# A decoder layer's software pipeline: keys behind the convolution's rows, dt products and the upper weighted sum at the period's end

### What is the reference?

```
# mixer: inner = 1024
h  = rmsnorm(x) ; xp = bitlinear(h, W_in)
xc = depthwise_conv1d(xp, 4 taps)
dt = clip(softplus(bitlinear(xc, W_dt)))
b_t, c_t = split(clip(bitlinear(xc, W_x), -5, 5))
alpha = exp(clip(dt * A)) ; prefix = cumprod(alpha)
y  = silu(prefix * cumsum(dt * b_t / prefix_shift) * tanh(c_t))
x  = layernorm(x + x + bitlinear(y, W_out))
# weighted average over the past: keys x, values ctx (RWKV's wkv)
x  = layernorm(x + wkv(time_decay, time_first, k=x, v=ctx))
# feed-forward: hidden 2048, then a 4-bit rounding with one scale for the whole tensor
f  = ternary(gelu(ternary(x, W1) + b1), W2) + b2
x  = layernorm(x + round4(f))
```

### Which lines change?

The instructions stay the same; their order in the lists of four engines changes, and two waits with it. `keys(b)` moves behind the convolution's rows of b+2: TensorE's `keys` now waits for their reader (`rb_done`), `average_back` no longer does, and `conv_tokens` waits for the mixer's readers (`out_read`) instead of the key exponentials (`ek_done`). The dt products of b+2 stand at the end of period b, behind the keys, instead of at the start of period b+1, with the feed-forward's last part between their halves; on VectorE their output stands between the lower and the upper weighted sum. Feed-forward steps 1 to 7 stand behind `mixer_out`, with the convolution's transposes between them; VectorE and ScalarE follow that order.

```diff
@@ -481,13 +481,13 @@
                 mixer_rsqrt(0)
 
             def body(b):
+                at(mixed_rsqrt, b - 1)
                 at(x_scaled, b + 2)
-                at(mixed_rsqrt, b - 1)
+                at(mixer_rsqrt, b)
                 at(hidden_low, b - 1, 0)
                 at(hidden_low, b - 1, 1)
                 at(hidden_low, b - 1, 2)
                 at(hidden_low, b - 1, 3)
-                at(mixer_rsqrt, b)
                 at(hidden_low, b - 1, 4)
                 at(hidden_low, b - 1, 5)
                 at(hidden_low, b - 1, 6)
@@ -767,7 +767,6 @@
                 tanh(1)
                 conv_tap(2, 0)
                 conv_tap(2, 1)
-                keys(0)
                 silu(1, 0)
                 silu(1, 1)
                 conv_rounded(2, 0)
@@ -775,43 +774,44 @@
                 conv_channels(2, 0)
                 conv_channels(2, 1)
                 row_scales(2)
+                keys(0)
                 denominator(0)
 
             def body(b):
-                at(x_squares, b + 2)
                 at(softplus_exp, b + 1, 0)
                 at(softplus_exp, b + 1, 1)
+                at(x_squares, b + 2)
                 at(softplus_log, b + 1, 0)
                 at(softplus_log, b + 1, 1)
+                at(alpha, b + 1, 0)
                 at(y_rounded, b, 0)
-                at(alpha, b + 1, 0)
                 at(x2_high, b - 1)
                 at(alpha, b + 1, 1)
                 at(y_rounded, b, 1)
-                at(gelu, b - 1, 0)
                 at(y_channels, b, 0)
                 at(x_transposed, b + 2)
-                at(gelu, b - 1, 1)
+                at(sum_abs, b + 1, 0)
                 at(y_channels, b, 1)
-                at(sum_abs, b + 1, 0)
-                at(gelu, b - 1, 2)
+                at(gelu, b - 1, 0)
                 at(sum_abs, b + 1, 1)
-                at(tanh, b + 1)
-                at(gelu, b - 1, 3)
                 at(conv_tap, b + 2, 0)
                 at(conv_tap, b + 2, 1)
+                at(tanh, b + 1)
+                at(gelu, b - 1, 1)
+                at(gelu, b - 1, 2)
+                at(gelu, b - 1, 3)
                 at(gelu, b - 1, 4)
+                at(conv_rounded, b + 2, 0)
                 at(gelu, b - 1, 5)
+                at(conv_rounded, b + 2, 1)
                 at(gelu, b - 1, 6)
+                at(conv_channels, b + 2, 0)
                 at(gelu, b - 1, 7)
-                at(keys, b)
-                at(conv_rounded, b + 2, 0)
                 at(silu, b + 1, 0)
                 at(silu, b + 1, 1)
-                at(conv_rounded, b + 2, 1)
-                at(conv_channels, b + 2, 0)
                 at(conv_channels, b + 2, 1)
                 at(row_scales, b + 2)
+                at(keys, b)
                 at(denominator, b)
 
             run(act, prologue, body)
@@ -1235,27 +1235,27 @@
                 mixer_norm(0)
                 conv(2, 1)
                 conv_scales(2, 0)
+                conv_scales(2, 1)
                 values(0)
-                conv_scales(2, 1)
                 wkv_below(0)
                 wkv_above(0)
+                product_out(2, DT_OUT, 0)
+                product_out(2, DT_OUT, 1)
 
             def body(b):
-                at(x_maximum, b + 2)
-                at(product_out, b + 1, DT_OUT, 0)
-                at(product_out, b + 1, DT_OUT, 1)
                 at(average, b - 1)
                 at(product_out, b + 1, B_OUT, 0)
                 at(mixed, b - 1)
+                at(product_out, b + 1, B_OUT, 1)
+                at(mixed_norm, b - 1)
                 at(y_scales, b, 0)
-                at(mixed_norm, b - 1)
+                at(x_maximum, b + 2)
                 at(ffn_out, b - 2)
-                at(product_out, b + 1, B_OUT, 1)
                 at(x2_low, b - 1)
-                at(x_quantised, b + 2)
-                at(y_scales, b, 1)
                 at(decay, b + 1, 0)
                 at(dt_b, b + 1, 0)
+                at(y_scales, b, 1)
+                at(x_quantised, b + 2)
                 at(recurrence, b + 1, 0)
                 at(product_out, b + 1, C_OUT, 0)
                 at(decay, b + 1, 1)
@@ -1263,22 +1263,24 @@
                 at(recurrence, b + 1, 1)
                 at(largest, b + 1, 0)
                 at(product_out, b + 1, C_OUT, 1)
+                at(projected, b + 2)
                 at(prefix, b + 1, 0)
+                at(mixer_out, b)
                 at(finite, b + 1, 0)
-                at(projected, b + 2)
+                at(mixer_norm, b)
+                at(conv, b + 2, 0)
+                at(conv, b + 2, 1)
                 at(largest, b + 1, 1)
+                at(conv_scales, b + 2, 0)
                 at(prefix, b + 1, 1)
+                at(conv_scales, b + 2, 1)
                 at(finite, b + 1, 1)
-                at(mixer_out, b)
-                at(conv, b + 2, 0)
-                at(mixer_norm, b)
-                at(conv, b + 2, 1)
                 at(state, b + 1, 0)
-                at(conv_scales, b + 2, 0)
                 at(state, b + 1, 1)
                 at(values, b)
                 at(wkv_below, b)
-                at(conv_scales, b + 2, 1)
+                at(product_out, b + 2, DT_OUT, 0)
+                at(product_out, b + 2, DT_OUT, 1)
                 at(wkv_above, b)
 
             run(dve, prologue, body)
@@ -1382,7 +1384,7 @@
                 if i == 0:
                     wait(pe, r1_done, b)
                     if not isinstance(b, int) or b >= 2:
-                        wait(pe, ek_done, b - 2)
+                        wait(pe, out_read, b - 2)
                 else:
                     wait(pe, cf_done, b, 1)
                 for k in range(KI):
@@ -1463,6 +1465,8 @@
             def keys(b):
                 wait(pe, x1_done, b)
                 wait(pe, out_read, b)
+                if not isinstance(b, int) or b + 2 < B:
+                    wait(pe, rb_done, b + 2)
                 if isinstance(b, int) and b == 0:
                     pe.wait_ge(ffn_ready.sem, 1)
                 to_channels()
@@ -1471,8 +1475,6 @@
 
                 wait(pe, y0_done, b)
                 wait(pe, ek_done, b)
-                if not isinstance(b, int) or b + 2 < B:
-                    wait(pe, rb_done, b + 2)
                 for i in range(TT):
                     for m in range(KD):
                         last = t.transpose(two[:, i * D + m * P:i * D + (m + 1) * P], ekv[:, m, i * P:(i + 1) * P], ident[:])
@@ -1562,44 +1564,46 @@
                 products(1, C_OUT, 1)
                 projected(2)
                 mixer_out(0)
-                keys(0)
                 conv_tokens(2, 0)
                 conv_tokens(2, 1)
                 conv_channels(2, 0)
                 conv_channels(2, 1)
                 conv_rows(2)
+                keys(0)
+                products(2, DT_OUT, 0)
+                products(2, DT_OUT, 1)
 
             def body(b):
-                at(products, b + 1, DT_OUT, 0)
-                at(products, b + 1, DT_OUT, 1)
                 at(products, b + 1, B_OUT, 0)
                 at(average_back, b - 1)
+                at(products, b + 1, B_OUT, 1)
                 at(y_tokens, b, 0)
-                at(products, b + 1, B_OUT, 1)
+                at(products, b + 1, C_OUT, 0)
                 at(x2_transposed, b - 1)
                 at(y_tokens, b, 1)
-                at(products, b + 1, C_OUT, 0)
                 at(ffn, b - 1, 0)
                 at(y_channels, b, 0)
                 at(x_transposed, b + 2)
-                at(ffn, b - 1, 1)
                 at(y_channels, b, 1)
                 at(products, b + 1, C_OUT, 1)
+                at(projected, b + 2)
+                at(mixer_out, b)
+                at(ffn, b - 1, 1)
                 at(ffn, b - 1, 2)
-                at(projected, b + 2)
                 at(ffn, b - 1, 3)
-                at(mixer_out, b)
                 at(ffn, b - 1, 4)
+                at(conv_tokens, b + 2, 0)
                 at(ffn, b - 1, 5)
+                at(conv_tokens, b + 2, 1)
                 at(ffn, b - 1, 6)
+                at(conv_channels, b + 2, 0)
                 at(ffn, b - 1, 7)
-                at(keys, b)
-                at(conv_tokens, b + 2, 0)
-                at(ffn_last, b - 1)
-                at(conv_tokens, b + 2, 1)
-                at(conv_channels, b + 2, 0)
                 at(conv_channels, b + 2, 1)
                 at(conv_rows, b + 2)
+                at(keys, b)
+                at(products, b + 2, DT_OUT, 0)
+                at(ffn_last, b - 1)
+                at(products, b + 2, DT_OUT, 1)
 
             run(pe, prologue, body)
```

### Where does the old version spend its time?

The page is one execution under the profiler, slowest core; times in us unless marked ns, Lnnn a source line. Parts: engine busy times, 40 slices in busy tenths (PEclk is TensorE's granted clock), DMA queues, the critical chain, the costliest instruction groups (busy, mean ns, idle before and its releaser), DMA issues.

```text
span 1125.7 us, 12503 instructions
## 1 busy us (share of the span) xinstructions
PE 655.9 (58%) x4298; PEld 486.7 (43%) x4298; DVE 789.3 (70%) x1274; ACT 655.4 (58%) x917; POOL 141.0 (13%) x151
## 2 busy tenths in 40 slices
PE   0213442517347777787668677758775796593800
PEld 0112331316236644664555466536643673452500
DVE  1916799868886886987697767976797697416155
ACT  7767745385336675667556556656565666463533
POOL 1100000000010130013001201120011012030211
PEclk9955686568758996998789878987888898696955
DMA  9501422001002000200020002000100100203225
GB/s 362 218 0 59 185 74 75 1 0 57 0 0 76 1 1 1 94 1 1 0 95 1 1 0 93 0 0 4 71 0 0 50 27 1 75 1 126 80 103 195
DMA packets 18398, 59.88 MB, mean 53 GB/s; under 512 B 1712, under 2 KB 1712, under 8 KB 15280
## 3 DMA queue, kind: packets, MB, share of 16 engines
q1 hardware_dynamic: 18352, 59.29, 14.3%
HBM read 46.70 MB, written 12.58 MB: 53 GB/s over the span
## 4 chain that ended last, share of the span: by engine, by line
PE 33%; DVE 27%; ACT 20%; issue 17%; DMA 2%; POOL 1%; DVEq 0%; SPq 0%; ACTq 0%; POOLq 0%
PE big L1350 11%; PE hid L1496 8%; PE pair L1508 6%; ACT work L533 3%; PE two L1401 2%; DVE work L1059 2%; DVE work L1052 2%; ACT work L597 2%; DVE work L994 2%; ACT work L596 2%; DVE sm L974 1%; ACT work L712 1%; PE two L1430 1%; ACT work L608 1%; DVE work L882 1%
## 5 line engine op out<-in xcount | busy, mean ns | idle before, releaser
L1496 PE MATMUL hid<-work,w_late 128*128 128x256 f16 x1024 | 133.9, 289 | 14.7 <-ACT work L704 12.3
L1508 PE MATMUL pair<-w_late,work 128*128 128x512 f16 x512 | 129.5, 402 | 3.5 <-POOL work L459 3.5
L1350 PE MATMUL big<-work,w_x 128*128 128x256 bf16 x1024 | 126.3, 285 | 5.6 <-DVE work L994 5.6
L459 POOL TENSOR_TENSOR work<-work 128x512 f16<-128x512 f32 x64 | 85.7, 1340 | 344.2 <-ACT work L714 344.2
L1496 PEld LDWEIGHTS hid<-work,w_late 128*128 128x128 f16 x1024 | 105.0, 103 | 41.4 <-ACT work L704 15.3
L1350 PEld LDWEIGHTS big<-work,w_x 128*128 128x128 fp8e4 x1024 | 105.4, 103 | 22.3 <-issue 6.1
L994 DVE TENSOR_TENSOR work<-big,work 128x512 f32<-128x512 f32 x96 | 63.6, 684 | 66.8 <-PE big L1350 66.3
L704 ACT ACTIVATE work<-hid,pk,sc 128x256 f32<-128x256 f32 x128 | 67.7, 557 | 61.1 <-PE hid L1496 58.4
L1350 PE MATMUL big<-work,w_dt 128*128 128x256 bf16 x512 | 79.2, 333 | 2.6 <-issue 2.6
L712 ACT ACTIVATE work<-work,sc 128x512 f32<-128x512 f32 x64 | 46.2, 723 | 55.7 <-PE pair L1508 54.5
L1508 PEld LDWEIGHTS pair<-w_late,work 128*128 128x128 f16 x512 | 52.4, 103 | 60.4 <-issue 12.0
(11 more groups left out here) (183 smaller groups left out, 1482.3 us busy)
## 6 DMA issues: line engine op xcount, KB each, us to landing
work<-x SPq DMA_DIRECT2D x16, 512.0 KB, 5.4
work<-w SPq DMA_DIRECT2D x8, 1024.0 KB, 4.9
work<-wx SPq DMA_DIRECT2D x7, 1024.0 KB, 23.9
w_late<-wdt SPq DMA_DIRECT2D x4, 1024.0 KB, 13.8
work<-ctxt SPq DMA_DIRECT2D x8, 512.0 KB, 4.1
x_dram<-work SPq DMA_DIRECT2D x8, 512.0 KB, 3.1
y_dram<-work SPq DMA_DIRECT2D x16, 256.0 KB, 2.0
work<-x_dram SPq DMA_DIRECT2D x8, 512.0 KB, 5.9
```

Of the source, the lines that this page charges most:

```text
L459: g.tensor_tensor(hl[:, o], h[:, o], hh[:, o], ALU.subtract).then_inc(hl_done.sem, 1)
L1350: last = t.matmul(big[use % NB][:, j], w[:, k, n0 + j * P:n0 + (j + 1) * P], rhs[:, k], start=(k == 0), stop=(k == kn - 1))
L1496: last = t.matmul(hid[i][:], w1v[:, k, m * P:(m + 1) * P], part_[:, k], start=(k == 0 and n == 0), stop=(k == KD - 1 and n == 1))
L1508: last = t.matmul(pair[i][:], part_[:, o, i * P:(i + 1) * P], w2v[:, m], start=(m == 0 and n == 0), stop=(m == KH - 1 and n == 1))
```

### How long did it take before?

| | before |
|---|---|
| median of 3 runs | 1127.34 us |
| profiled execution, time | 1127.52 us |
| profiled execution, span | 1125.7 us |
| busy TensorE (matmul) | 655.9 us, 58% |
| busy VectorE | 789.3 us, 70% |
| busy ScalarE | 655.4 us, 58% |
| busy GpSimd | 141.0 us, 13% |
| chain that ended last | PE 33%, DVE 27%, ACT 20%, issue 17% |

### What was predicted before the run?

No engine alone was taken to bound the 109.2 us period (VectorE busy 83.4); the rest was handing over one two-bank PSUM area. 10 us less in each of five periods, near 48 in all, gave 1079 us, range 1035 to 1120.

### What happened to the run time?

Slower: a run takes 0.71% more time than it did.

The changed kernel takes 1137.32 us, the median of 5 runs (1134.34 to 1138.08), beside 1129.2 us for the kernel before (5 runs, 1126.48 to 1129.51). The ratio is 1.0071, with a 95% interval of 1.005 to 1.0091: slower by 0.7%. The profiled execution took 1138.08 us, its span is 1136.3 us.

A forecast was written before the change was run, and what follows sets the result against it.

The forecast's parts named there:

- the rounds of the convolution leave the period's end: Period's end: 20 us of convolution rounds move under feed-forward steps 4 to 7; keys-to-multiply stretch falls from 36 to about 26 us.
- the middle of the period comes out even: Middle of the period: cover lost around feed-forward steps 1 to 3 is offset by earlier products and projection; no net change.
- the lost cover: Middle of the period: feed-forward steps 1 to 3 now stand behind the mixer's product, so they cover less; taken as offset.
- the ends of the program change little: Start and end of the program: little change expected, no size given.
- the gain lies in five periods: Five periods with a convolution still ahead: 10 us gained in each, near 48 us in all.
- the convolution's handoffs could interleave badly with the gelu steps: ScalarE, feed-forward steps 1 to 7: each handoff waits a 3.5 us step; period gains 2 to 4 us, about 1140; slower 0.15.

### Why was the prediction wrong?

The prediction was 1079 us, from 10 us gained in each of five periods and nothing at the ends; measured were 1137.3 us against 1129.2. The main cause of the loss: one part of the change, the move of GpSimd's input multiply behind the second norm's rsqrt, put that 2.35 us multiply beside a VectorE clip, which grew from 0.69 to 2.77 us on the way to the second norm. With that one step put back the kernel took 1118.8 us, 18.5 us less. Two more costs came at the start (11.8 us) and at the drain (11.1 us): with all three put back it took 1099.2 us, 2.6% faster than the kernel before. The 20 us from there to the forecast are the gain of the periods, which was set too high: 10 us each were forecast, and with all three costs gone they gain 5.8 (538.9 us for the five before, 509.7 then).

- **That the rounds of the convolution leave the period's end: right.** The stretch from the end of feed-forward step 7 to the average's multiply was forecast to go from 36 to 26 us; it went to 28.0. Of that, 8.2 us lie ahead of the keys (6 were estimated) and 19.8 us behind.

- **That the middle of the period comes out even: wrong, and the largest miss inside the period.** From the average's closing copy to the end of step 7 the kernel before took 71.8 us, the changed one 76.5. With the multiply put back at the head of GpSimd's body it was 73.0 us (561.52 to 634.56). So the thought that earlier products pay for the lost cover was off by 1.2 us, and 3.5 us came from a thing that the prediction never looked at: the diff's GpSimd part, and what VectorE does at the moment when GpSimd's multiply starts. The multiply itself was in no sum, since it is the same instruction as before on an engine that is 13% busy.

- **That the multiply costs by its overlap, and not by what depends on it: shown for most of it.** With the real multiply put back, an idle multiply that nothing reads, tied to the moment of the clip, brought the kernel from 1118.8 to 1133.9 us: four of the five periods grew by 2.9 to 3.5 us, the one with the shortest meeting by 0.6. The same idle multiply at a moment when VectorE waits gave 1122.1 us, with the five periods together 1.0 us longer. So 11.8 of the 18.5 us are the overlap alone; for the rest that isn't shown. The Trainium skill, in "SBUF — State Buffer", section "SBUF: two separate sides", says that GpSimd shares one pair of SBUF ports with those VectorE instructions that run in a 2-port mode or have two SBUF inputs, as an exclusive lock: whichever starts first holds it for its whole instruction, and the other is blocked. The traces agree: the stretched clips end 0.5 to 0.6 us behind the end of the multiply that started ahead of them, whether they began 0.13 us behind its start (2.77 us long) or 1.13 us (1.31 us long). Which mode the clip runs in, no run shows.

- **That a longer clip costs its own 2.1 us, as was expected when the multiply was put back: too small.** The periods had lost 3.2 to 4.7 us. In the last two, about 1.3 us came on top through TensorE: it idled 3.33 us instead of 1.25 ahead of the transposes of the normed rows, and these took 1.97 us at a granted clock of 0.50 instead of 1.09 us at 1.00; the next transposes took 0.8 us more. With the idle multiply on the clip the same transposes again took 1.97 us behind 3.31 us of idleness, at 0.50. How the first three periods come to their loss isn't divided, and the loss doesn't always follow: in the kernel with the keys ahead of the rounds in the start-up, one period with a clip of 2.81 us was only 1.1 us longer than the same period without a longer clip.

- **That the ends of the program change little: wrong by 20 us.** The start-up grew by 10.3 us and the drain by 9.4 us. An order that hides the convolution's rounds under the feed-forward has nothing to hide them under before the first feed-forward has started, so there the keys and weighted sums stand in series behind the rounds (VectorE idle for 13.57 us ahead of the lower weighted sum, which starts 20 us later than before); with the keys ahead of the rounds in the start-up alone the kernel took 1125.5 us. In the drain there are no rounds left to hide, but the SiLU still stands ahead of the keys (3.3 us on the chain) and the feed-forward behind the mixer's product; with the last four bodies in the old order it took 1126.2 us. What the feed-forward's place costs there was not measured by itself.

- **That the gain lies in five periods: right in kind.** The five periods together went from 538.9 to 527.2 us, 2.3 us each, and with the overlap removed to 508.9, 6.0 us each, where 10 were forecast (five times 10 is 50; the prediction counted 48). In the third period the end then gained 8.2 us of the 10 (36.1 to 27.9) and the middle lost 1.2. And the first two periods, which took 105.6 and 105.8 us before and not the 109.2 that the forecast gave to all five, gained only 5.7 and 3.9.

- **That the convolution's handoffs could interleave badly with the gelu steps (the way to a slower kernel that the prediction named, about 1140 us): near in number, by luck.** It had the period grow by 2 to 4 us; the five periods became 2.3 us shorter each, and it was the two ends that grew, by 19.7 us together. Whether handoffs wait for gelu steps anywhere was not tried by itself.

- **A second reading of the middle fell too.** That the scales of the mixer's first tile delay the second norm's transposes seemed worth 1 to 2 us a period; with the scales moved ahead the kernel became 11.7 us slower (1130.5 against 1118.8). In the period read closely the products behind them waited 2.50 us for their buffers, but that period grew by 0.4 us only; where the loss comes from is open.

### What carries over to other kernels?

A reordering is priced three times: in the steady period, in the start-up and in the drain, for an order that pays by overlap costs where its partner is missing. For every step that moves on an engine with much idle time, look up what its neighbours do at the new moment; here one step on GpSimd, the least busy engine, cost 18.5 us, more than the 8 us by which the change lost. An instruction that shows another duration with the same shape is the first thing to look for in two traces, ahead of any wait.

### What did the runs show of the hardware that was not expected?

- A VectorE clip of 128x1024 f32 takes 0.69 us alone and, in the changed kernel, up to 2.82 us beside a GpSimd multiply of 2.36 us; the lost time is booked as the clip's own duration and as VectorE's busy time (789.3 to 802.9 us, 9.3 of it in the clips), not as a wait.
- The clip's loss depends on when it starts: a clip 0.13 us behind the start of a 2.35 us multiply loses 2.1 us, one 1.13 us behind the start of a 1.90 us multiply 0.6 us.
- The same eight transposes took 1.09 us behind 1.25 us of TensorE's idleness, at a granted clock of 1.00, and 1.97 us behind 3.33 us, at 0.50: a clip 2.1 us longer on VectorE came back as a period 3.4 us longer.
- The idle time just ahead does not settle the clock by itself: with the multiply put back, the 32 products of the input projection took 3.81 us behind 3.52 us of idleness in the first of the five periods, and 5.33 us behind 3.27 us in the fourth.
